# Three sums and sixteen weight slots in the expert stage, and a causal attention walked from the first token tile with 64 constant matmuls ahead of it

## The chip, the cores and the metric

One core of one Trainium2 chip runs the whole program in one launch. The metric is the device time in microseconds (us), the median of a few executions. TensorE is written PE, its weight load PEld, VectorE DVE, ScalarE ACT, GpSimd POOL, SyncE SP. The granted TensorE clock is given as a share of 2.4 GHz, so 1.00 is 2.4 GHz and 0.50 is 1.2 GHz.

## The reference, cut to what matters

Input x is 4 x 512 tokens of 256 features. Four layers follow, each as x + layernorm(layer(layernorm(x))): a delta-rule attention, a mixture of experts, a causal softmax attention, and a gated FFN with 2:4 sparsity. The two that the change touches:

```python
# mixture of experts: 64 routed experts, top 6 of each token, plus one shared
scores = softmax(x @ w_router.T);  topw, topi = top_k(scores, 6)
combine[t, topi] += topw
for e in range(64):
    routed += combine[:, e, None] * ((silu(x @ wg[e]) * (x @ wv[e])) @ wo[e])
return routed + (silu(x @ swg) * (x @ swv)) @ swo

# causal attention: 16 heads of 16, 512 tokens a batch, rope on q and k
scores = einsum(q, k) / 4;  scores[key > query] = -inf
return (softmax(scores) @ v) @ Wo.T
```

## The kernel before

The program is a chain of phases. Each phase has one block of instructions for every engine and ends in a barrier of all engines, so a phase starts when the slowest engine of the one before it is done.

**Zeros** (`phase_delta_invert`, L556 to L564). SP writes zeros over the slot buffer `xs_dram` (40 transfers) and over the second sum buffer `sum_dram[1]` (5 transfers) and a pad of the first (1). DVE meanwhile works through a serial recurrence. The zeros are first needed at the dispatch, far later.

**Dispatch** writes the shared expert's result into `sum_dram[0]` and scatters every token to its slots: 160 tiles (`XT`) of 128 slots, sorted by expert. An expert has about two tiles; the last tiles are empty.

**Experts** (`phase_experts`, L1288 to L1462) runs a software pipeline over the 160 tiles. For tile n: ACT issues the load of the 128 slots (`load`, 134.5 KB); PE transposes them (`x_part`); ACT copies them out of PSUM; PE multiplies by gate and value weights (`gv_part`, L1380); ACT and DVE form the gated product; PE transposes it (`h_part`) and multiplies by the output weights (`y_part`, L1391); DVE scales the result (`take_y`, L1438); POOL adds it to rows of a sum in DRAM with an indirect accumulating DMA (`add`, L1335). SP loads the expert's weights (608 KB, L1353) only where a tile has another expert than the one before it; it may run `NW` = 8 tiles ahead of `y_part`. Two adds to one buffer may not be in flight at once, so even tiles go to `sum_dram[0]` and odd tiles to `sum_dram[1]`, and add n waits for add n-2. That wait also gives back buffers: `y_free` is counted up there, and DVE's `find(n)` (L1458) and `take_y(n)` wait for it. There are `NB` = 4 slot buffers; ACT's `load(n)` waits until DVE's `find(n-4)` has read the old one. Every engine is in order: what stands behind a waiting instruction waits too. PE reads the weight slot's number from memory into a register inside `gv_part` and again inside `y_part`.

**Combine** (`phase_combine`, L1465 to L1498). SP loads both sums, 512 KB for each of four batches, DVE adds them and takes statistics.

**Attention** (`phase_attention`, L1674 to L1897). The work is 64 groups, one for each of 16 token tiles and 4 sets of heads. The tile's place t = 0 to 3 in its batch says how many key blocks it has, t + 1. The list `order` (L1684) goes through a batch from t = 3 down to t = 0. At step k, PE computes the scores of group k (L1812), the values of group k-4 (L1854), the turned scores of group k-2 in two halves (L1843) and the turned queries of group k-1 (L1828). Around the first three steps of each tile it also finishes an earlier tile (L1877, L1885, L1893). DVE takes maxima of the scores of group k (L1732 over earlier blocks where t > 0, L1739 over the diagonal block); the next group's scores wait for all of them. ACT takes exponentials (L1767), POOL masks them (L1720). PE's first instruction waits for the load of `wo` (L1711).

Of the kernel before, what the change touches and what calls it, by code (L numbers as in the profile page):

```python
# [13 lines left out]
F32 = mybir.dt.float32  # L14
# [26 lines left out]
NW = 8  # L41
# [494 lines left out]
def phase_delta_invert(nc, st, mkv, att, zeros, xs_dram, sum_dram, zero_sem):  # L536
# [6 lines left out]
    with ExitStack() as ctx:  # L543
# [10 lines left out]
        def _(sp):  # L554
# [5 lines left out]
            flat_ = sum_dram[1].rearrange("(p r) d -> p (r d)", p=P)  # L560
            for lo in range(0, flat_.shape[1], w):
                hi = min(lo + w, flat_.shape[1])
                sp.dma_start(flat_[:, lo:hi], zeros[:, 0:hi - lo]).then_inc(zero_sem, 16)
# [727 lines left out]
def phase_experts(nc, st, rt, xs_dram, sum_dram, zero_sem, n_zero, w_in):  # L1291
# [3 lines left out]
    NB = 4  # L1295
    YB = 8
    with ExitStack() as ctx:
# [3 lines left out]
        added = [sem(f"added{i}") for i in range(2)]  # L1301
# [23 lines left out]
        def _(pool):  # L1325
# [13 lines left out]
            pipeline(pool, XT, YB, (1, add))  # L1339
            for done in added:  # L1340
                pool.wait_ge(done, 8 * XT)
# [17 lines left out]
        def _(pe):  # L1359
# [8 lines left out]
            def x_part(n, k):  # L1368
                pe.wait_ge(ld_x[k % NB], 4 * (n - k % NB) + 16)
# [4 lines left out]

            def gv_part(n, k):
                w = slot(pe, n)
                pe.wait_ge(ld_w[k], 2 * (n - k) + 16)
# [7 lines left out]
            def y_part(n, k):  # L1385
                w = slot(pe, n)
# [9 lines left out]
            pipeline(pe, XT, NW, (3, h_part), (0, x_part), (1, gv_part), (4, y_part))  # L1396

        @block.scalar
        def _(act):
# [20 lines left out]
            pipeline(act, XT, NB, (5, take_h), (2, take_x), (0, load), (3, gate))  # L1420

        @block.vector
        def _(dve):
# [17 lines left out]
            def match(n, k):  # L1441
                dve.wait_ge(ld_x[k % NB], 4 * (n - k % NB) + 16)
# [21 lines left out]
def phase_combine(nc, st, sum_dram, yout):  # L1464

    with ExitStack() as ctx:
        sb, ps, sem = opener(nc, ctx, "cb")
        y_ok, stat, agg = (sem(n) for n in ("y", "stat", "agg"))
        ld = [[sem(f"ld{i}_{b}") for b in range(B)] for i in range(2)]
        more = sb("more", [P, NT, D])  # L1470
# [4 lines left out]
        def _(sp):  # L1475
            for b in range(B):
                for i, dst in enumerate((yout, more)):
# [3 lines left out]
            for i in range(2):  # L1481
                for b in range(B):
                    sp.wait_ge(ld[i][b], 16)

        @block.vector
        def _(dve):
            for b in range(B):
                for i in range(2):
                    dve.wait_ge(ld[i][b], 16)
                own = slice(b * TB, (b + 1) * TB)  # L1490
# [732 lines left out]
```

## Time and profile before

| | us |
|---|---|
| median of the runs | 1760.35 |
| lowest and highest of 3 runs | 1752.85, 1804.7 |
| the profiled execution | 1770.97 |
| its span, first to last instruction | 1769.2 |

The profiled execution is one of its own and lies 10.6 us above the median. Times in the trace count from the start of its span. The expert stage runs from about 657 to 1131, the combine to 1151, the causal attention from 1238 to 1525. In the whole span PE is busy 1281.2 us (72%), DVE 899.9 (51%), POOL 613.3 (35%), ACT 574.9 (32%), and the mean granted clock is 0.835. A busy PE in the records is not PE at its peak, since the ends of its matmuls are modelled. Idle time of an engine costs nothing unless that engine, or what it releases, comes last.

### The profile page before, as it was taken

What the parts mean: (1) busy time and instruction counts of PE and PEld (TensorE: products, weight loads), DVE (VectorE), ACT (ScalarE), POOL (GpSimd) and SP (SyncE); (2) the same over time, 40 slices, a digit from 0 to 9 for tenths busy, and PEclk for the clock granted to TensorE, in tenths of its full rate; (3) what the DMA queues carried; (4) which work ended last, traced back from release to release, by engine and by line L of the source; (5) the groups of instructions that cost most, each with busy time, mean ns of one, the idle gap of its engine ahead of it and who ended that gap; (6) DMA issues with size and microseconds to landing.
All of it is one profiled execution on the core that took longest, in us unless ns stands there. A gap on an engine that the chain in (4) does not pass through costs nothing. (4 is left out here: it accounts for less than half of the span.)

```text
span 1769.2 us, 51701 instructions
## 1 busy us (share of the span) xinstructions
PE 1281.2 (72%) x17016; PEld 889.7 (50%) x17018; DVE 899.9 (51%) x3047; ACT 574.9 (32%) x1508; POOL 613.3 (35%) x684
## 2 busy tenths in 40 slices
PE   4764115796455529999999999158799999389994
PEld 2454115784332216666666677136566666246663
DVE  3463794657782203444444455354455555446664
ACT  3421002433421103333333333034245445333333
POOL 0010002471217743555555566245011111234443
PEclk9855555998657759999999999669599999689997
DMA  2089870000003337888888866500000000100001
GB/s 78 11 117 66 256 304 3 1 0 6 2 24 121 133 106 180 202 204 209 205 197 197 209 116 106 122 19 1 7 2 2 2 2 2 61 12 0 0 0 48
DMA packets 114512, 147.42 MB, mean 83 GB/s; under 512 B 43008, under 2 KB 94464, under 8 KB 114176
## 3 DMA queue, kind: packets, MB, share of 16 engines
q1 hardware_dynamic: 63600, 89.60, 20.3%
q0 software_dynamic: 27648, 34.21, 11.4%
q10 hardware_dynamic: 23184, 22.57, 4.8%
q8 instruction: 47, 0.77, 0.2%
q14 instruction: 33, 0.27, 0.1%
HBM read 138.87 MB, written 67.24 MB: 116 GB/s over the span
## 5 line engine op out<-in xcount | busy, mean ns | idle before, releaser
L1335 POOL DMA_INDIRECT sum_dram<-ex_y,ex_idx x160 | 249.2, 1558 | 217.7 <-DMA sum_dram<-ex_y,ex_idx 147.9
L1380 PE MATMUL ex_p_gv<-ex_w,ex_xt 128*128 x640 | 224.6, 474 | 22.1 <-ACT ex_xt L1407 8.9
L1391 PE MATMUL ex_p_y<-ex_w,ex_ht 128*128 x640 | 165.8, 382 | 0.3 <-issue 0.3
L1380 PEld LDWEIGHTS ex_p_gv<-ex_w,ex_xt 128*128 128x128 f32 x640 | 110.3, 192 | 69.7 <-issue 36.3
L1391 PEld LDWEIGHTS ex_p_y<-ex_w,ex_ht 128*128 128x128 f32 x640 | 119.9, 190 | 46.0 <-issue 12.7
L1767 ACT ACTIVATE at_pt<-at_p_r 128x1024 f32<-128x1024 f32 (+3 forms) x128 | 90.0, 704 | 120.9 <-PE at_p_r L1843 115.5
L1720 POOL TENSOR_SCALAR_AFFINE_SELECT at_pt<-at_pt 128x512 f32<-128x512 f32 x64 | 40.8, 637 | 238.1 <-ACT at_pt L1767 238.1
L1843 PE MATMUL at_p_r<-at_q,ad_kt 32*128 32x128 f32 x1280 | 116.2, 313 | 3.3 <-DVE ad_qa L1739 3.0
L1732 DVE TENSOR_REDUCE at_off<-at_p_r 128x2 f32<-128x768 f32 (+2 forms) x96 | 66.2, 689 | 89.2 <-PE at_p_r L1812 88.8
L1281 POOL DMA_INDIRECT xs_dram<-dp_stg,dp_posu x96 | 92.6, 965 | 49.0 <-issue 24.7
L1843 PEld LDWEIGHTS at_p_r<-at_q,ad_kt 32*128 32x128 f32 x1280 | 91.1, 206 | 27.6 <-issue 16.6
L1412 ACT ACTIVATE ex_sg<-ex_p_gv 128x176 f32<-128x176 f32 x160 | 50.8, 318 | 161.6 <-PE ex_p_gv L1380 156.6
L1417 ACT ACTIVATE ex_ht<-ex_p_h 128x256 f32<-128x256 f32 x160 | 61.5, 384 | 122.9 <-PE ex_p_h L1365 120.3
L1433 DVE TENSOR_TENSOR ex_h<-ex_sg,ex_p_gv 128x176 f32<-128x176 f32 x160 | 53.5, 334 | 90.6 <-ACT ex_sg L1412 89.6
L1458 DVE SCALAR_TENSOR_TENSOR ex_idx<-ex_xs,ex_none 128x1 uint32<-128x1 f32 x160 | 25.0, 156 | 136.6 <-POOLq L1332 136.0
L1371 PE MATMUL ex_p_x<-cst,ex_xs 128*128 128x128 f32 x320 | 62.5, 278 | 37.7 <-DMA ex_xs<-xs_dram 37.5
L1438 DVE TENSOR_SCALAR ex_y<-ex_p_y,ex_score 128x256 f32<-128x256 f32 x160 | 77.1, 482 | 16.5 <-PE ex_p_y L1391 9.6
L1812 PE MATMUL at_p_r<-ad_kt,ad_qt 32*128 32x384 f32 (+3 forms) x512 | 65.9, 549 | 17.3 <-DVE ad_qa L1739 10.6
L1407 ACT ACTIVATE ex_xt<-ex_p_x 128x256 f32<-128x256 f32 x160 | 60.5, 378 | 39.5 <-PE ex_p_x L1371 39.2
L461 POOL TENSOR_TENSOR dw_tbd<-att,cst 128x256 f32<-128x256 f32 x32 | 24.1, 755 | 118.8 <-PEq L692 73.2
L2066 PE MATMUL ff_p_g<-ff_wgu,ff_xt 128*128 128x512 f32 x128 | 62.9, 615 | 0.0
L1365 PE MATMUL ex_p_h<-cst,ex_h 128*128 128x128 f32 x320 | 61.2, 273 | 0.7 <-DVE ex_h L1433 0.6
(262 smaller groups left out, 2674.8 us busy)
## 6 DMA issues: line engine op xcount, KB each, us to landing
ex_w<-in_w_x SPq DMA_DIRECT2D x160, 608.0 KB
xs_dram<-zeros SPq DMA_DIRECT2D x40, 538.0 KB, 7.4
ex_xs<-xs_dram ACTq DMA_DIRECT2D x160, 134.5 KB
kvb_dram<-kvb SPq DMA_DIRECT2D x4, 1088.0 KB
mkv<-kvb_dram SPq DMA_DIRECT2D x64, 68.0 KB
sum_dram<-ex_y,ex_idx POOLq DMA_INDIRECT x160
sum_dram<-zeros SPq DMA_DIRECT2D x4, 538.0 KB, 9.0
x_res<-in_x SPq DMA_DIRECT2D x4, 512.0 KB, 7.1
```

The source lines that it names most:

```text
L1281: pool.indirect_dma_start(xs_dram, bass.IndirectOffsetOnAxis(posu[u][:, k:k + 1], 0), stg[u][:, :], None).then_inc(scat[u], 16)
L1335: pool.indirect_dma_start(sum_dram[k % 2], bass.IndirectOffsetOnAxis(idx[k][:, 0:1], 0), y[k][:, :], None, compute_op=ALU.add).then_inc(ad ...
L1371: last = pe.transpose(p_x[k % 2][:, c * P:(c + 1) * P], xs[:, k % NB, c * P:(c + 1) * P], st.c("ident"))
L1380: last = pe.matmul(p_gv[k % 2][:, 0:2 * FE], xt[:, k % 2, c, :], w_[:, ds(w, 1), c * 2 * FE:(c + 1) * 2 * FE].rearrange("p o f -> p (o f)" ...
L1391: last = pe.matmul(p_y[k % 2][:, 0:D], ht[:, k % 2, c, :], w_[:, ds(w, 1), own].rearrange("p o f -> p (o f)"), start=c == 0, stop=c == KF - 1)
L1417: act.activation(ht[:, k % 2], p_h[k % 2][:, 0:KF * P].rearrange("p (c t) -> p c t", c=KF), ACT.Copy).then_inc(ht_ok, 1)
L1438: dve.tensor_scalar(y[k][:, :], p_y[k % 2][:, 0:D], score[:, k, :], None, ALU.mult).then_inc(y_ok, 1)
L1732: dve.tensor_reduce(off[:, k % 2, 2 * half:2 * half + 2], bank[:, :, 0:t * P], AX.X, ALU.max).then_inc(off_ok, 1)
L1767: act.activation(pt[:, i % PB, 2 * half:2 * half + 2, 0:(t + 1) * P], turned_bank(i, half)[:, :, 0:(t + 1) * P], ACT.Exp).then_inc(exp_ok, 1)
L1812: last = pe.matmul(score_bank(i, half)[:, j, 0:(t + 1) * P], ad.qt[own, m, n * P:(n + 1) * P], ad.kt[own, m, b * L:b * L + (t + 1) * P], s ...
L1843: last = pe.matmul(bank[:, j, c * P:(c + 1) * P], ad.kt[own, m, lo:lo + P], q1[own, i % QB, :], start=True, stop=True)
L2066: last = pe.matmul(bank[:, :], xt[:, u, c, :], wgu[:, c, m, j * 512:(j + 1) * 512], start=c == 0, stop=c == KD - 1)
```

## The change

Five edits in two stages. The third sum gets its own zeros, its own accumulating chain and its own load and add in the combine. The weights may be loaded 16 tiles ahead instead of 8. There are 8 slot buffers instead of 4, and ACT issues a slot load 5 steps ahead of its copy instead of 2. PE reads both weight slot numbers at the head of a step, before its first transpose. In the attention, `order` goes upward through every batch, and PE starts with 64 bf16 matmuls of constants into a PSUM tile that is overwritten later, ahead of its wait for `wo`.

```diff
-NW = 8
+NW = 16
+NS = 3
@@ zeros
-            flat_ = sum_dram[1].rearrange("(p r) d -> p (r d)", p=P)
-            for lo in range(0, flat_.shape[1], w):
...
+            for more in sum_dram[1:]:
+                flat_ = more.rearrange("(p r) d -> p (r d)", p=P)
+                for lo in range(0, flat_.shape[1], w):
...
@@ experts
-    NB = 4
+    NB = 8
     YB = 8
+    UP = YB * NS
...
-        added = [sem(f"added{i}") for i in range(2)]
+        added = [sem(f"added{i}") for i in range(NS)]
...
-            def add(n, k):
-                if not (isinstance(n, int) and n < 2):
-                    pool.wait_ge(added[k % 2], 8 * (n - k % 2))
+            def add(n, k, turns):
+
+                if not (isinstance(n, int) and n < NS):
+                    pool.wait_ge(added[k % NS], 16 * turns)
                     pool.sem_inc(y_free, 1)
                 pool.wait_ge(y_ok, n + 3)
                 pool.sem_inc(begun, 1)
-                pool.indirect_dma_start(sum_dram[k % 2], bass.IndirectOffsetOnAxis(idx[k][:, 0:1], 0), y[k][:, :], None,
-                                        compute_op=ALU.add).then_inc(added[k % 2], 16)
+                pool.indirect_dma_start(sum_dram[k % NS], bass.IndirectOffsetOnAxis(idx[k % YB][:, 0:1], 0),
+                                        y[k % YB][:, :], None, compute_op=ALU.add).then_inc(added[k % NS], 16)
...
+            def gv_slot(n, k):
+                at["gv"] = slot(pe, n)
+
+            def y_slot(n, k):
+                at["y"] = slot(pe, n)
...
-            pipeline(pe, XT, NW, (3, h_part), (0, x_part), (1, gv_part), (4, y_part))
+            pipeline(pe, XT, NW, (1, gv_slot), (4, y_slot), (3, h_part), (0, x_part), (1, gv_part), (4, y_part))
...
-            pipeline(act, XT, NB, (5, take_h), (2, take_x), (0, load), (3, gate))
+            pipeline(act, XT, NB, (8, take_h), (5, take_x), (0, load), (6, gate))
@@ combine
-                for i, dst in enumerate((yout, more)):
+                for i, dst in enumerate((yout, *more)):
...
-                dve.tensor_tensor(yout[:, own, :], yout[:, own, :], more[:, own, :], ALU.add).then_inc(y_ok, 1)
-                dve.wait_ge(y_ok, b + 1)
...
+                for i in range(1, NS):
                     dve.wait_ge(ld[i][b], 16)
+                    if b + i > 1:
+                        dve.wait_ge(y_ok, (NS - 1) * b + i - 1)
+                    dve.tensor_tensor(yout[:, own, :], yout[:, own, :], more[i - 1][:, own, :], ALU.add).then_inc(y_ok, 1)
+                dve.wait_ge(y_ok, (NS - 1) * (b + 1))
@@ attention
+    WARM = 64
...
-        order = [b * TB + t for b in range(B) for t in reversed(range(TB))]
+        order = list(range(NT))
...
         @block.tensor
         def _(pe):
+            for _ in range(WARM):
+                pe.matmul(p_m[:, 0:P], st.cb[:, 0, :], st.cb[:, 2, :], start=True, stop=True)
             pe.wait_ge(w_ld, 16)
```

## Rows read from the trace of the kernel before

**Rows 1.** Windows: us, busy (count) of PE, PEld, DVE, ACT, POOL; clock, DMA share, GB/s.
```profile
1020.00:1100.00 80.00, 80.00 (x386) 61.06 (x385) 43.31 (x225) 31.24 (x96) 50.26 (x33) 1.00 0.65 109
```
**Rows 2.** Windows of line L1391 alone (PE, PEld), four records to a tile.
```profile
680.00:1020.00 340.00, 122.89 (x473) 88.25 (x472) 0.99 0.88 203
1020.00:1100.00 80.00, 32.88 (x128) 24.21 (x128) 1.00 0.65 109
```
**Rows 3.** Waits, 620 to 1140: who for whom, total us, times, longest.
```profile
POOL sum_dram L1335 <- DMA sum_dram<-ex_y,ex_idx: 147.9, 78, 3.3
DVE ex_idx L1458 <- POOLq L1332: 136.0, 92, 4.1
...
PE ex_p_gv L1380 <- DMA ex_w<-in_w_x: 7.3, 9, 2.6
```
**Rows 4.** Timeline of POOL: start, us, line, in brackets idle before and releaser.
```profile
842.99 1.56 POOL L1335 DMA_INDIRECT sum_dram<-ex_y,ex_idx  x1 [0.30 <-issue]
846.09 1.55 POOL L1335 DMA_INDIRECT sum_dram<-ex_y,ex_idx  x1 [1.54 <-DMA sum_dram<-ex_y,ex_idx]
```
**Rows 5.** Timeline, the end of the expert stage.
```profile
1112.57 0.48 DVE L1438 TENSOR_SCALAR ex_y<-ex_p_y,ex_score 128x256 f32<-128x256 f32 x1 [0.38 <-PE ex_p_y L1391]
...
1118.60 1.55 POOL L1335 DMA_INDIRECT sum_dram<-ex_y,ex_idx  x1 [1.07 <-DMA sum_dram<-ex_y,ex_idx]
...
1123.19 1.55 POOL L1335 DMA_INDIRECT sum_dram<-ex_y,ex_idx  x1 [0.95 <-DMA sum_dram<-ex_y,ex_idx]
```
**Rows 6.** The combine: one window while it loads, and its last add in the timeline.
```profile
1136.00:1138.00 2.00, 0.00 (x0) 0.00 (x0) 0.59 (x1) 0.00 (x0) 0.00 (x0) 0.50 1.10 349
```
```profile
1147.31 1.23 DVE L1491 TENSOR_TENSOR y_first<-y_first,cb_more 128x1024 f32<-128x1024 f32 x1 [1.16 <-DMA cb_more<-sum_dram]
```
**Rows 7.** Timeline of the stage that writes the zeros: SP's last issue, DVE's last group.
```profile
249.13 1.23 SPq L564 DMA_DIRECT2D sum_dram<-zeros  x1
...
261.10 8.23 DVE L624 TENSOR_TENSOR att<-di_bank,mkv 128x512 f32<-128x512 f32 x8 [1.21 <-PE di_bank L581]
```
**Rows 8.** Windows of the attention: rest of batch 0 in two, then batches 1 to 3.
```profile
1241.40:1282.30 40.90, 34.81 (x287) 22.89 (x287) 19.96 (x70) 10.42 (x14) 2.55 (x4) 0.50 0.00 1
1282.30:1314.10 31.80, 31.49 (x466) 22.50 (x466) 16.20 (x90) 16.59 (x35) 5.74 (x9) 1.00 0.01 2
1314.10:1381.40 67.30, 64.44 (x829) 42.91 (x828) 38.28 (x165) 30.26 (x62) 10.20 (x16) 0.92 0.01 2
1381.40:1444.20 62.80, 59.86 (x825) 40.40 (x824) 38.19 (x165) 30.18 (x62) 10.20 (x16) 1.00 0.01 2
1444.20:1522.60 78.40, 72.94 (x898) 47.63 (x897) 40.18 (x170) 34.35 (x73) 12.11 (x19) 0.93 0.01 2
```
**Rows 9.** Timeline of the attention's opening.
```profile
1238.75 0.35 SPq L1711 DMA_DIRECT2D at_wo<-in_wo_a  x1
...
1241.38 2.09 PE L1812 MATMUL at_p_r<-ad_kt,ad_qt 32*128 32x512 f32 x8 [6.77 <-DMA at_wo<-in_wo_a]
```
**Rows 10.** Timeline of POOL's mask, one for a group: at half clock, at full clock.
```profile
1272.67 0.64 POOL L1720 TENSOR_SCALAR_AFFINE_SELECT at_pt<-at_pt 128x512 f32<-128x512 f32 x1 [6.93 <-ACT at_pt L1767]
...
1347.21 0.64 POOL L1720 TENSOR_SCALAR_AFFINE_SELECT at_pt<-at_pt 128x512 f32<-128x512 f32 x1 [4.33 <-ACT at_pt L1767]
```
**Rows 11.** Windows of PE: its first busy one after 1164, and the clock's rise.
```profile
1171.00:1172.00 1.00, 1.00 (x4) 0.50 0.00 0
...
1176.00:1177.00 1.00, 1.00 (x4) 0.62 0.00 0
```
**Rows 12.** Timeline of PE: scores at a change from t = 0 to t = 3; bf16 matmuls.
```profile
1448.62 1.14 PE L1812 MATMUL at_p_r<-ad_kt,ad_qt 32*128 32x512 f32 x8 [0.46 <-DVE ad_qa L1739]
```
```profile
518.35 0.63 PE L1145 MATMUL dp_p_r<-rt_cum,cst_bf 128*128 128x512 bf16 x1
518.78 0.63 PE L1146 MATMUL dp_p_r<-rt_sel,cst_bf 128*128 128x512 bf16 x1
```
**Rows 13.** Windows: the attention's last microseconds.
```profile
1516.20:1523.00 6.80, 4.21 (x24) 2.28 (x22) 1.11 (x3) 1.88 (x5) 0.60 (x1) 0.89 0.00 0
```

More of the change, by code:

```diff
@@ L1334, in add @@
                 pool.sem_inc(begun, 1)
-                pool.indirect_dma_start(sum_dram[k % 2], bass.IndirectOffsetOnAxis(idx[k][:, 0:1], 0), y[k][:, :], None,
-                                        compute_op=ALU.add).then_inc(added[k % 2], 16)
+                pool.indirect_dma_start(sum_dram[k % NS], bass.IndirectOffsetOnAxis(idx[k % YB][:, 0:1], 0),
+                                        y[k % YB][:, :], None, compute_op=ALU.add).then_inc(added[k % NS], 16)
             pool.wait_ge(zero_sem, 16 * n_zero)
-            pipeline(pool, XT, YB, (1, add))
-            for done in added:
-                pool.wait_ge(done, 8 * XT)
+            for n in range(UP):
+                add(n, n, n // NS)
+            with pool.Fori(1, XT // UP) as c:
+                for k in range(UP):
+                    add(UP * c + k, k, YB * c + k // NS)
+            for n in range(XT // UP * UP, XT):
+                add(n, n, n // NS)
+            for i, done in enumerate(added):
+                pool.wait_ge(done, 16 * len(range(i, XT, NS)))
         @block.sync
@@ L1385, in y_part @@
             def y_part(n, k):
-                w = slot(pe, n)
+                w = at["y"]
                 pe.wait_ge(ht_ok, n + 1)
@@ L1468, in phase_combine @@
         y_ok, stat, agg = (sem(n) for n in ("y", "stat", "agg"))
-        ld = [[sem(f"ld{i}_{b}") for b in range(B)] for i in range(2)]
-        more = sb("more", [P, NT, D])
+        ld = [[sem(f"ld{i}_{b}") for b in range(B)] for i in range(NS)]
+        more = [sb(f"more{i}", [P, NT, D]) for i in range(1, NS)]
         stats = sb("stats", [P, NT, 6])
@@ L1480, in _ @@
                                  ).then_inc(ld[i][b], 16)
-            for i in range(2):
+            for i in range(NS):
                 for b in range(B):
@@ L1487, in _ @@
             for b in range(B):
-                for i in range(2):
+                own = slice(b * TB, (b + 1) * TB)
+                dve.wait_ge(ld[0][b], 16)
+                for i in range(1, NS):
                     dve.wait_ge(ld[i][b], 16)
-                own = slice(b * TB, (b + 1) * TB)
-                dve.tensor_tensor(yout[:, own, :], yout[:, own, :], more[:, own, :], ALU.add).then_inc(y_ok, 1)
-                dve.wait_ge(y_ok, b + 1)
+                    if b + i > 1:
+                        dve.wait_ge(y_ok, (NS - 1) * b + i - 1)
+                    dve.tensor_tensor(yout[:, own, :], yout[:, own, :], more[i - 1][:, own, :], ALU.add).then_inc(y_ok, 1)
+                dve.wait_ge(y_ok, (NS - 1) * (b + 1))
                 for n in range(b * TB, (b + 1) * TB):
@@ L2130, in build @@
     xs_dram = nc.dram_tensor("xs_dram", (XT * P, XW), F32, kind="Internal").ap()
-    sum_dram = [nc.dram_tensor(f"sum{i}_dram", (T + P, D), F32, kind="Internal").ap() for i in range(2)]
+    sum_dram = [nc.dram_tensor(f"sum{i}_dram", (T + P, D), F32, kind="Internal").ap() for i in range(NS)]
     with ExitStack() as ctx:
```

15 lines of the change are left out of this document (8 added, 7 removed).

## The prediction

> **What bounds the kernel now.** I read the page's slices first, to see which stages are long and where the clock sags; then windows over the stages; then the waits inside the two stages that the change touches; then the timeline where a wait had to be understood.
>
> In the expert stage the last 32 tiles need no weights, PE is busy all 80 us of their window [rows 1], and 128 records of L1391 make 32 tiles, 2.50 us a tile. That is PE's floor. From 680 to 1020, with weights arriving, 473 records make 118 tiles in 340 us: 2.88 us a tile, with the DMA engines busy 0.88 at 203 GB/s [rows 2]. The difference, 0.38 us on 118 tiles or 44 us, is what this stretch can give. Who takes it: POOL waits 147.9 us for its own adds to land, and DVE's L1458 waits 136.0 us for POOL to hand buffers back, while PE waits for weights 7.3 us in all [rows 3]. L1458 stands ahead of everything else that DVE does for the next tile and gates ACT's slot loads, so the wait reaches PE. The timeline shows the rhythm: one add goes 0.30 us behind the last, the next waits for a landing [rows 4]. Two chains carry one add each and a tile needs one add, so an add's turnaround is 2 x 2.88 = 5.8 us. With nothing else on the queues it is 1123.19 - 1118.60 = 4.6 us [rows 5]. So two chains are the bound there, and close behind them are two others: the DMA engines, 0.88 x 2.88 = 2.53 us of full work a tile, and PE at 2.50.
>
> In the attention, PE is the bound at full clock: batch 2 takes 62.8 us with PE busy 59.9. Batch 0 takes 40.9 + 31.8 = 72.7 us and its first 40.9 run wholly at 0.50; batch 1 takes 67.3 at a mean clock of 0.92; batch 3 with the drain 78.4 at 0.93 [rows 8]. A group of t = 3 takes 6.93 + 0.64 = 7.6 us at the low clock and 5.0 at the high one [rows 10]: 1.5 times, not twice.
>
> **The change part by part.**
>
> *Third chain, more slots, earlier slot loads, slot numbers read at the head.* One answer: they remove waits from the same loop. Three chains at a turnaround of 5.8 us allow 1.93 us a tile; POOL's own issue allows 1.56 + 0.30 = 1.86 [rows 4]. Both are under 2.50, so the adds leave the path. Late next is the DMA. I take it at 0.975 of full, 2.53 / 0.975 = 2.60 us a tile: above the 0.88 seen, below the 1.10 that the share reaches when only plain loads run [rows 6]. That gives 118 x (2.88 - 2.60) = -33 us. The bounds: -44 where PE's floor is met, 0 where the throughput stays at 203 GB/s. The slot numbers at the head save only sequencer waits under running matmuls, since PE is full without them in rows 1: 0. Slot loads start five steps early; they are hidden, and in the start they cost: four more slot loads of 134.5 KB go out ahead of the first weights, 0.54 MB at 349 GB/s [rows 6], 1.5 us, of which I take +1 (0 to +3).
>
> The Trainium skill (DMA: Bandwidth & Descriptors, Queues, rings and completion order) says that all queues share the same engines, which take turns between them packet by packet, so a third chain adds no engine. It speaks against the change; by it alone the stretch could end at 2.53 us a tile, -41. The trace agrees so far that the share is already 0.88.
>
> *The drain.* DVE has the last tile's result at 1112.57 + 0.48 = 1113.05 and POOL issues the last add at 1123.19, since every add waits for the one two before [rows 5]. Without that wait the adds of the last tiles leave at POOL's 1.86 us; with one still in the queue at 1113.05 the last leaves near 1115.5: -7.5 us (0 to -8).
>
> *The combine.* 2.1 MB more at 349 GB/s [rows 6] is +6.0 us. DVE's two adds of 1.23 us a batch stay under the 4.5 us that a batch's three loads take (1.57 MB), so only the last could show: +6.0 to +7.3. I take +6.
>
> *Zeros.* Five more issues of 1.23 us behind 249.13 end SP near 256.6. DVE's last group ends at 269.3 [rows 7], so the recurrence covers them, and their landing too; the buffer is needed 250 us later. 0; uncovered it would be +6.
>
> *The 64 matmuls.* bf16 matmuls of 512 columns start 0.43 us apart at the low clock [rows 12], so 128 columns take 0.107 us. After 1171 the clock rose within 5 to 6 us of a busy PE [rows 11]; taking 4.6 us from PE's free moment near 1238.3 (SP's first issue is at 1238.75), 43 matmuls are slow and 21 take half, 5.7 us in all, to 1244.0. The scores start at 1241.38 now, held by `wo` [rows 9]. So most of it is covered, the rest is +2.6 us (+3.7 if all 64 are slow). What is queued behind it is the whole stage.
>
> *The order upward, at full clock.* PE's work is the same, 4 x 59.9 = 239.6. Going down, each change from t = 0 to t = 3 leaves PE waiting for DVE's maxima over four blocks while its own light groups are soon done [rows 12], 2.9 us a batch [rows 8]. Going up, a light group follows a heavy one, PE has the heavy group's turned scores and values to do, and DVE's chain is covered; only t = 1 steps leave some tenths: 1.5 us a batch, 6 in all. The low-clock stretches in batches 1 and 3, 67.3 - 62.8 = 4.5 us each, follow those waits and should go with them. The opening has little to do on four light groups, about 3 us of bubbles. The end is heavier: the last group is t = 3, its exponentials, mask and values come on top of the 2.6 us that PE idles at the end now [rows 13], 8.5 us. Sum 239.6 + 6 + 3 + 8.5 = 257 against 281.2, the sum of rows 8: -24 us. It falls to -5 where the opening runs at the low clock.
>
> **Sum:** -33 + 1 - 7.5 + 6 + 0 + 2.6 - 24 = -55 us. Against the profiled execution, 1770.97, that is 1716; it lies 10.6 us above the median, so by the median 1760.35 - 55 = 1705.
>
> **The rivals.**
>
> *The clock falls again in the opening.* The scores of four light groups leave PE idle more than half of its first 4 us. For it: the low stretches of batches 1 and 3 follow windows in which PE was only partly busy. Against: from the third group on PE has turned scores and values to do. Price: the part of batch 0 before t = 3, some 37 us at full clock, takes 1.5 times as long, +19: 1724. The Trainium skill (TensorE: Matmul & The Clock Gate, HAM oscillation) warns that gaps in PE's work let the clock go back to half; rows 8 agree.
>
> *The DMA is the bound already.* If three adds in flight only stretch every transfer, the stretch stays at 2.88 us a tile. For it: 0.88 busy, and 5.8 us against 4.6 for an add under load. Against: the engines move 349 GB/s in the combine and 203 here, and POOL and DVE wait, which a full DMA would not need. Price +33: 1738.
>
> *Slower.* The same contention, past its turning point: with the turnaround of an add above 3 x 2.88 = 8.6 us three chains are slower than two are now. At 10.2 us a tile takes 3.4 us, 118 x 0.52 = +61 in place of -33, in sum +39: 1799. Against: the load adds 1.2 us now, it would have to add 5.6.
>
> *It does nothing in the attention and the first gain halves:* covered by the first two together, +19 + 33: 1757.
>
> **How the numbers follow.** My forecast 0.60; the clock falls 0.19; DMA bound 0.13; both 0.04; slower 0.04. The forecast's own range is 1688 to 1722 (PE's floor and full cover below, 2.70 us a tile above). The range of all, leaving out at most 2 in 10, is 1685 to 1740. A difference of about 2%, 35 us, is what a measurement of this kernel can tell from none, so faster means below 1725. Faster: 0.57 of the forecast, 0.11 of the clock rival, 0.04 of the DMA rival, 0.72. Slower: 0.04. Within 2%: 0.24.
>
> **What the profile would show.** Right: in the weights' stretch 2.5 to 2.65 us a tile, DMA share above 0.93, POOL waiting for DVE and not for DMA, L1458 hardly waiting; the last add within 4 us of the last result; combine 6 us longer; attention with the clock at 1.00 from about 1243 on, no stretch at 0.50 between batches, first scores to last result in 257 us. Wrong: a share above 0.95 with 2.8 us a tile (DMA), a clock of 0.50 after 1248 (the opening), waits of the slot loads or of PE for weights that were not there.

## The result, and the profile after

The changed kernel takes 1802.36 us (median of 4 runs, 1801.08 to 1804.21) against 1762.18 us before (now 4 runs, 1752.85 to 1804.7): a ratio of 1.0247 with a 95% interval of 1.0204 to 1.029. The kernel has a slower state with a lower granted clock, to which the 1804.7 belongs; such runs are left out of every ratio here. It is slower by about 40 us. The forecast was 1705 in a range of 1685 to 1740, so it had the sign wrong and the range missed by 62 us. The profiled execution took 1803.21 us (span 1801.4), 32.2 above the profiled one before; where these 32 us lie can be read stage by stage from the first transfer that SP issues in each:

| stretch, from issue to issue | before | after | difference |
|---|---|---|---|
| start to the first expert weight | 660.2 | 661.4 | +1.2 |
| experts, to the first load of the combine | 471.6 | 503.8 | **+32.2** |
| combine, to the load of the next stage | 34.9 | 40.4 | +5.5 |
| next stage, to `wo` of the attention | 72.1 | 72.0 | -0.1 |
| attention, to the first load of the FFN | 301.1 | 294.6 | -6.5 |

The expert stage was to win 39.5 us in all and lost 32. Everything else together is near zero.

**Tiles and waits of the expert stage.** Windows of the line of `y_part` (L1409 now; PE, PEld, clock, DMA share, GB/s), and the waits from 620 to 1180, against [rows 2, 3]:

```profile
680.00:1020.00 340.00, 115.32 (x432) 85.07 (x432) 0.95 0.80 186
```
```profile
POOL sum_dram L1339 <- DVE ex_y L1456: 218.0, 128, 19.8
...
PEld ex_p_gv L1398 <- issue: 73.1, 57, 5.8
PE ex_p_gv L1398 <- DMA ex_w<-in_w_x: 58.3, 28, 5.6
...
POOL sum_dram L1339 <- DMA sum_dram<-ex_y,ex_idx: 23.2, 23, 2.0
...
DVE ex_y L1456 <- POOLq L1336: 0.6, 1, 0.6
```

432 records are 108 tiles in 340 us, 3.15 us a tile, where 118 tiles went through before. The adds did leave the path, as forecast: POOL's waits for landings fell from 147.9 to 23.2 us and DVE's wait for buffers from 136.0 to 0.6. But DMA share and throughput fell too, to 0.80 and 186 GB/s, so the DMA engines are not what holds the stage. PE now waits for its weights, 58.3 us where it was 7.3, although 16 slots should have them there 16 tiles early. The prediction had named that wait as a sign of being wrong.

**SP.** SP may issue the load of tile n once `y_part` of tile n-8 is done, or of n-16 in the changed kernel. So its lead is counted against `y_part`. The timeline of SP gives the count of weight loads issued up to 900, before and after; the windows give the matmuls of `y_part` in the same time (L1391, now L1409), four records to a tile. Two rows are of before, then two of after:

```profile
660.25 237.32 SPq L1353 DMA_DIRECT2D ex_w<-in_w_x  x86
```
```profile
655.00:900.00 245.00, 82.36 (x316) 59.16 (x316) 0.97 0.84 195
```
```profile
661.45 236.86 SPq L1363 DMA_DIRECT2D ex_w<-in_w_x  x78
```
```profile
655.00:900.00 245.00, 77.72 (x292) 57.54 (x292) 0.92 0.77 182
```

Before, 86 loads were issued and 79 tiles were through `y_part`: 7 ahead, where 8 are allowed. After, it is 78 and 73: 5 ahead, where 16 are allowed. `gv_part`, which uses the weights first, runs three tiles ahead of `y_part`, so for it SP is only 2 tiles ahead now, and 3 to 4 before. Before, SP did reach its limit now and then; this is the row of its waits in the stage:

```profile
SPq L1353 <- PE ex_p_y L1391: 8.0, 8, 3.3
```

In the changed kernel its lead stays at 7 tiles or fewer from 680 to 1020. So the 16 slots could bring nothing, and SP itself is late. Two issues around one stop, and the records of the loop's own line on SP (L151: the count up, the branch, the first instruction of the next pass), all of the changed kernel:

```profile
701.71 0.35 SPq L1363 DMA_DIRECT2D ex_w<-in_w_x  x1
```
```profile
L151 SPq COMPARE_BRANCH  x1: 53/53/53, 702.5 to 702.5; - x1
L151 SPq FUSED_REGOPS  x1: 59/59/59, 708.3 to 708.3; - x1
```
```profile
710.78 0.10 SPq L1363 DMA_DIRECT2D ex_w<-in_w_x  x1
```

The branch back to the loop's head starts at 702.5 and the next instruction at 708.3. In between SP shows nothing, and two loads that stand 2.5 to 3.5 us apart elsewhere stand 9.1 us apart here. The load at 710.78 is the 17th. PE's 17th tile starts 0.3 us behind it, and the 18th waits again, for the landing of weights that left SP at 713.88:

```profile
711.09 1.45 PE L1398 MATMUL ex_p_gv<-ex_w,ex_xt 128*128 x4 [1.46 <-DMA ex_w<-in_w_x]
...
717.98 2.71 PE L1398 MATMUL ex_p_gv<-ex_w,ex_xt 128*128 x4 [4.12 <-DMA ex_w<-in_w_x]
```

The same records of the kernel before have 0.2 us between branch and next instruction. `NW` is also the unrolling of SP's loop (`pipeline(sp, XT, NW, ...)`): one pass leaves 138 records on SP before and 274 after. The page's table of queues has a trace of it; this is the row of before, then of after:

```profile
q14 instruction: 33, 0.27, 0.1%
```
```profile
q14 instruction: 81, 0.66, 0.1%
```

These are packets of 8192 B of instructions, 48 more in the whole run. Most of them come as five in each pass of SP's loop. Of the first five, two start inside the stop, at 705.9 and 706.2, and the others at 709.7, 712.2 and 734.6. The Trainium skill (Vector Engine (DVE) Microarchitecture Reference, Instruction fetch and dispatch) says that an instruction is 64 bytes wide, by which such a packet would be 128 instructions, an estimate; the rows show the packets, not what is in them.

**The end of the stage.** The last result of DVE, at 1152.61 + 0.48, and POOL's last add, against [rows 5]:

```profile
1152.61 0.48 DVE L1456 TENSOR_SCALAR ex_y<-ex_p_y,ex_score 128x256 f32<-128x256 f32 x1 [0.38 <-PE ex_p_y L1409]
```
```profile
1156.43 1.55 POOL L1339 DMA_INDIRECT sum_dram<-ex_y,ex_idx  x1 [0.30 <-issue]
```

3.3 us apart, where they were 10.1: -6.8, forecast -7.5. The stage is longer in spite of it.

**Combine and zeros**, against [rows 6, 7]:

```profile
1165.24 0.41 SPq L1496 DMA_DIRECT2D y_first<-sum_dram  x1
...
1186.69 1.23 DVE L1512 TENSOR_TENSOR y_first<-y_first,cb_more 128x1024 f32<-128x1024 f32 x1 [0.15 <-DMA cb_more<-sum_dram]
```
```profile
258.04 1.25 SPq L566 DMA_DIRECT2D sum_dram<-zeros  x1
...
263.02 8.23 DVE L626 TENSOR_TENSOR att<-di_bank,mkv 128x512 f32<-128x512 f32 x8 [1.21 <-PE di_bank L583]
```

First issue to the end of the last add takes 1187.92 - 1165.24 = 22.7 us. Before it was 1148.54 - 1131.81 = 16.7, so +6.0, as forecast. SP is done with the zeros at 259.3 and DVE's group ends at 271.3: still covered.

**The attention.** Timeline of its opening and windows (PE, PEld, DVE, ACT, POOL; clock, DMA share, GB/s), against [rows 8, 9]:

```profile
1277.69 5.05 PE L1824 MATMUL at_p_m<-cst_bf 128*128 128x128 bf16 x64 [4.19 <-PEq L118]
1282.67 0.50 PE L1836 MATMUL at_p_r<-ad_kt,ad_qt 32*128 32x128 f32 x8
1284.20 0.50 PE L1836 MATMUL at_p_r<-ad_kt,ad_qt 32*128 32x128 f32 x8 [1.02 <-DVE ad_qa L1761]
```
```profile
1282.70:1286.00 3.30, 1.51 (x26) 1.01 (x27) 1.87 (x16) 0.98 (x2) 0.00 (x0) 1.00 0.00 0
1286.00:1288.00 2.00, 1.87 (x27) 1.33 (x23) 0.93 (x8) 1.51 (x4) 0.18 (x1) 0.83 0.00 0
1288.00:1341.00 53.00, 53.00 (x392) 32.21 (x392) 24.15 (x104) 15.93 (x34) 6.83 (x11) 0.50 0.00 1
...
1344.00:1420.00 76.00, 74.55 (x1038) 50.54 (x1034) 45.82 (x195) 37.98 (x74) 12.10 (x19) 1.00 0.01 2
```

The 64 matmuls take 5.05 us and lift the clock to 1.00. The scores start 5.0 us behind SP's first issue, 2.6 before: +2.4 us. Then PE is busy 1.51 of 3.3 us, each light group waiting for DVE's maxima, and the clock falls behind 1287 and stays at 0.50 for more than 53 us. This is the rival that had 0.19. After that the clock holds at 1.00 until 1553, two microseconds before the last result, without the low stretches of batches 1 and 3. From first score to last result: 1282.7 to 1555.5 = 272.8 us, where it was 281.7. The section on the attention tells how much of that is chance.

### The profile page after: what moved, and what is told of

Same layout as the page of the kernel before. It is cut to its first block and busy times, and to the rows that moved or that the text cites. A ratio compares the mean times of both kernels' runs of the same rounds, so it can differ in the third digit from the quotient of the medians.

```text
span 1801.4 us, 51547 instructions
## 1 busy us (share of the span) xinstructions
PE 1296.2 (72%) x17080; PEld 903.5 (50%) x17082; DVE 900.8 (50%) x3051; ACT 574.6 (32%) x1508; POOL 613.2 (34%) x684
## 5 line engine op out<-in xcount | busy, mean ns | idle before, releaser
L1398 PE MATMUL ex_p_gv<-ex_w,ex_xt 128*128 x640 | 232.2, 487 | 59.5 <-DMA ex_w<-in_w_x 58.3
L1409 PE MATMUL ex_p_y<-ex_w,ex_ht 128*128 x640 | 170.3, 390 | 0.0
L1398 PEld LDWEIGHTS ex_p_gv<-ex_w,ex_xt 128*128 128x128 f32 x640 | 114.7, 200 | 105.1 <-issue 73.1
L1409 PEld LDWEIGHTS ex_p_y<-ex_w,ex_ht 128*128 128x128 f32 x640 | 125.5, 196 | 44.6 <-issue 3.5
L1789 ACT ACTIVATE at_pt<-at_p_r 128x256 f32<-128x256 f32 (+3 forms) x128 | 90.0, 704 | 117.8 <-PE at_p_r L1867 114.1
L1754 DVE TENSOR_REDUCE at_off<-at_p_r 128x2 f32<-128x256 f32 (+2 forms) x96 | 66.1, 689 | 61.5 <-PE at_p_r L1836 61.1
L1836 PE MATMUL at_p_r<-ad_kt,ad_qt 32*128 32x256 f32 (+3 forms) x512 | 64.0, 536 | 4.0 <-DVE ad_qa L1761 2.6
L1761 DVE CUSTOM_DVE_ANT_0 at_junk<-at_p_r,cst,at_off 128x128 bf16<-128x128 f32 x192 | 59.8, 349 | 3.4
```

The lines of the kernel that those rows point to most:

```text
L1398: last = pe.matmul(p_gv[k % 2][:, 0:2 * FE], xt[:, k % 2, c, :], w_[:, ds(w, 1), c * 2 * FE:(c + 1) * 2 * FE].rearrange("p o f -> p (o f)" ...
L1409: last = pe.matmul(p_y[k % 2][:, 0:D], ht[:, k % 2, c, :], w_[:, ds(w, 1), own].rearrange("p o f -> p (o f)"), start=c == 0, stop=c == KF - 1)
L1754: dve.tensor_reduce(off[:, k % 2, 2 * half:2 * half + 2], bank[:, :, 0:t * P], AX.X, ALU.max).then_inc(off_ok, 1)
L1789: act.activation(pt[:, i % PB, 2 * half:2 * half + 2, 0:(t + 1) * P], turned_bank(i, half)[:, :, 0:(t + 1) * P], ACT.Exp).then_inc(exp_ok, 1)
L1836: last = pe.matmul(score_bank(i, half)[:, j, 0:(t + 1) * P], ad.qt[own, m, n * P:(n + 1) * P], ad.kt[own, m, b * L:b * L + (t + 1) * P], s ...
```

## The experiments

Each run is compared with the kernel before on the same chip, which had medians of 1762 to 1770 us; ratios carry their 95% intervals. "Stage" is the expert stage from SP's first weight to SP's first load of the combine in the profiled execution, "attention" from the load of `wo` to the first load of the FFN.

| run | what it is | us | ratio | stage | attention |
|---|---|---|---|---|---|
| e1 | after, 8 weight slots | 1752.27 | 0.9925 | 452.7 | 289.5 |
| e2 | e1, PE's loop of 16 | 1739.09 | 0.9847 | 452.7 | 282.8 |
| e3 | before, PE's loop of 16 | 1771.12 | 1.0025 | 472.1 | 306.4 |
| e4 | e1, fill in 4 steps | 1740.92 | 0.9846 | 454.2 | 285.7 |
| e5 | e1, SP's loop of 16 | 1801.72 | 1.0201 | 502.0 | 296.6 |
| e6 | after, SP's loop and lead of 8 | 1752.07 | 0.9956 | 451.1 | 296.6 |
| e9 | after, with a branch hint | 1741.61 | 0.9885 | 446.9 | 291.7 |
| e7 | e1, light SP | 1719.19 | 0.9712 | 417.6 | 296.7 |
| e8 | before, light SP | 1764.34 | 0.9987 | 464.2 | 289.7 |
| e14 | e7, 4 slot buffers | 1736.59 | 0.9819 | 436.7 | 294.6 |
| e10 | e7, attention of before | 1733.2 | 0.9792 | 417.7 | 300.7 |
| e12 | e7, without the 64 matmuls | 1715.39 | 0.9672 | 416.9 | 293.5 |
| e11 | e7, batch 0 downward | 1708.2 | 0.9631 | 417.1 | 284.8 |
| e13 | e7, fill in 16 steps | 1705.67 | 0.9654 | 417.5 | 283.9 |
| e15 | e11, fill in 8 steps | 1706.08 | 0.965 | 417.6 | 284.8 |

### Is it the 16 slots, and is it PE's loop?

My first suspect was PE, whose loop also grew to 16 tiles. Four runs:

```diff
e1:            -NW = 16
               +NW = 8
e2, on e1:     -pe.wait_ge(ld_w[k], 16 // NW * (n - k) + 16)
               +pe.wait_ge(ld_w[k % NW], 16 // NW * (n - k % NW) + 16)
               -pipeline(pe, XT, NW, ...)
               +pipeline(pe, XT, 16, ...)
e3:            the same edit on the kernel before
```

> The changed kernel with 8 weight slots in place of 16, and with them PE's and SP's expert loops unrolled by 8 tiles again; the third sum, 8 slot buffers, slot numbers at the head and the new attention stay. Loop-length theory (PE stops once a pass of its 16-tile loop to fetch instructions) and weight-depth theory (loads 16 tiles ahead crowd the DMA) both expect the regular stops of 4 to 5 us to go and the expert stage, 504 us from first weight issue to combine, to fall to about 440: some 1740 us in all. A theory that the slot numbers at the head stall PE expects no change, 1800.

> The same with 8 weight slots and SP's loop of 8 tiles, but PE's expert loop unrolled by 16 tiles. Loop-length theory: the stops come back once every 16 tiles, instruction packets on their queue rise again from about 46 to 80 or more, expert stage near 500 us, some 1795 to 1802 us. Weight-depth theory: no stops, the same as with 8 and 8, about 1740.

> The kernel before with one edit: PE's expert loop unrolled by 16 tiles instead of 8. Loop-length theory: nine stops of 4 to 5 us and a low clock behind each, partly in the shade of the waits for the adds: 1780 to 1805 us against 1762. Weight-depth theory and slot-number theory: no change, 1762.

e1 took 1752.27 us, ratio 0.9925 [0.9884, 0.9965], and its stage 452.7: with 8 slots 51 us of the stage are gone. The expectation had gone further, to a stage of 440 and 1740 us. e2 and e3 did not slow down, at 1739.09 (0.9847 [0.9774, 0.992]) and 1771.12 (1.0025 [0.9978, 1.0072]), with stages equal to those of e1 and of before. I had expected 1795 or so for e2. **The theory of PE's loop fell.** The instruction packets on q14 did not rise either: 35 in e1 and e2, 33 in e3 and before. e1 and e2 differ by 13 us in their medians without differing in the stage; in their profiled executions the attention differs by 6.7 us and the start of the stage by 5.2. More on the attention below.

### SP's loop

What is left of `NW` is SP's loop and the depth of the ring. e5 has the long loop on 8 slots, e6 the short loop on 16. e9 keeps the slots, the lead and SP's loop of 16 tiles and adds a hint that names the branch back ahead of time; its first pass stands ahead of the loop, which leaves eight taken branches of nine.

```diff
e5, on e1:     -cond=new).then_inc(ld_w[k], 16)
               +cond=new).then_inc(ld_w[k % NW], 16)
               -pipeline(sp, XT, NW, (0, load))
               +pipeline(sp, XT, 16, (0, load))
e6, on after:  +LA = 8
               -sp.sem_inc(y_ps, NW)
               +sp.sem_inc(y_ps, LA)
               -pipeline(sp, XT, NW, (0, load))
               +pipeline(sp, XT, LA, (0, load))
               (PE's loop, the semaphores and the other counts of y_ps go by LA too)
e9, on after:  -pipeline(sp, XT, NW, (0, load))
               +for n in range(NW): load(n, n)
               +with nc.Fori(0, XT // NW - 1, engines=[mybir.EngineType.SP], hint_back_edge=True) as c:
               +    for k in range(NW): load(NW * c + (NW + k), k)
```

> The kernel with three sums and 8 weight slots (1752 us), with one thing put back: SP's weight loop is unrolled by 16 again, still with 8 slots and 8 tiles of lead. Theory of SP's loop: in the changed kernel SP's branch back to the head of its 16-tile body is followed by 5.1 to 6.0 us without a record, with an 8-tile body by 0.2 us, and SP's way through a tile takes 2.5 us at least, the same as PE's floor, so SP has no lead to lose and PE waits. This run then has nine stops and takes 1790 to 1805, expert stage 495 to 505. Rival, the depth of 16 tiles of weights (too many transfers at once, more slots to share): no stops, 1745 to 1758, stage 453.

> The changed kernel with its 16 weight slots, but SP's loop of 8 tiles, 8 semaphores and a lead of 8 tiles. Theory of SP's loop: 1740 to 1758, stage about 453, gap behind SP's branch 0.2 us. Rival, something in 16 slots themselves (longer tensor, other addresses): 1790 to 1805.

> The changed kernel whole (16 slots, SP's loop of 16 tiles, lead 16), with one addition: an instruction at the head of each pass of SP's loop that names the branch back ahead of time. Theory of SP's loop, the stop being the fetching of the loop's head only when the branch is taken: the 5 to 6 us behind SP's branch shrink below 2 us, time 1745 to 1775. Rival, the stop comes from something else at the 16th tile (a semaphore or a slot taken again): the gap stays over 5 us and the time at 1800.

e5 took 1801.72 us, 1.0201 [1.0116, 1.0285], stage 502.0. e6 took 1752.07, 0.9956 [0.9913, 1.0], stage 451.1. e9 took 1741.61, 0.9885 [0.9808, 0.9962], stage 446.9, a little below the band of the expectation. Records from branch to branch and the time from SP's taken branch to its next record in the expert stage, both worked out from the trace's records:

```
          records a pass   us behind each taken branch
before    138              0.23 (first 0.28)
after     274              5.75 5.26 6.03 5.51 5.14 5.86 5.44 5.62 3.75
e5        274              5.44 5.04 5.22 5.79 5.82 5.31 5.13 5.40 3.72
e6        138              0.23 (first 0.28)
e9        275              0.18 (first 0.20)
```

The same in the rows of e9's loop line, the branch and the first instruction behind it, which is the hint:

```profile
L1368 SPq BRANCH_PREFETCH_HINT  x2: 36/46/55, 698.3 to 743.3; - x2
...
L1368 SPq COMPARE_BRANCH  x1: 73/73/73, 743.1 to 743.1; - x1
```

The page of e5 has 81 packets on q14 again, that of e6 has 35 and that of e9 38. The body of e9 has the same records as that of the changed kernel, and the hint on top. So it is shown: the loop body of 16 tiles on SP costs 5 to 6 us at a taken branch (3.7 at the last), nine branches sum to 48.4 us in the changed kernel and 46.9 in e5, and naming the branch ahead takes it away. The 16 slots themselves cost nothing and, with SP 5 to 7 tiles ahead of `y_part`, bring nothing that can be told apart (446.9 in e9 and 451.1 in e6, against 452.7 with 8).

That SP reads the body anew from memory in each pass is what the packets speak for; the records don't name it. The hint does more than bring the reading forward. In e9 one packet stands at 743.1, the first taken branch, and the next at 1085.5, so the seven other taken branches go by without one. Why is not shown.

### SP's way through a tile

e1 is only 19 us shorter in the stage than the kernel before, and its 340 us hold 495 / 4 = 124 tiles, 2.74 us each, not the 2.60 forecast. PE still waited 21.0 us for weights in it. Its SP shows why. Here are 15 loads at the end of the stage, where most move no data and nothing is waited for, and three groups of one tile's records:

```profile
1062.36 35.63 SPq L1363 DMA_DIRECT2D ex_w<-in_w_x  x15
```
```profile
L1359 SPq TENSOR_LOAD <-rt_new x1: 266/266/266, 702.3 to 702.3; - x1
L1359 SPq FUSED_REGOPS  x1: 152/152/152, 702.6 to 702.6; - x1
L1359 SPq SEQ_ASSERT  x1: 18/18/18, 702.8 to 702.8; - x1
```

14 steps in 35.5 us are 2.5 us a tile of SP's own instructions: three reads of a table, each with a range test behind it, address arithmetic, the issue. It equals PE's floor of 2.50. While weights arrive, a pass of 8 tiles takes SP of e1 about 22 us from branch to branch, 2.75 us a tile, without a wait for PE, and PE keeps the same pace, 2.74. An engine with nothing to spare can't get ahead. It was so before: there too most passes took 21.6 to 22.4 us, and only a few, in which SP waited for PE, took more. From SP's first weight issue to its last e1 is 7.3 us shorter than the kernel before (432.0 against 439.3), and the other 11.6 of its 19 us lie behind the last issue. e7 leaves the range tests out, e8 does it in the kernel before.

```diff
-e = sp.value_load(rt.erow[0:1, ds(n, 1)], min_val=0, max_val=NE)
-new = sp.value_load(rt.new[0:1, ds(n, 1)], min_val=0, max_val=1)
-w = slot(sp, n)
+e, new, w = (nc.s_assert_within(sp.value_load(row[0:1, ds(n, 1)]), 0, most,
+                                skip_runtime_bounds_check_because="...")
+             for row, most in ((rt.erow, NE), (rt.new, 1), (rt.slot, NW - 1)))
```

> Three sums, 8 slots (1752 us), with SP's three table reads of a tile (expert, new, slot) done without the range test that follows each one; the values are the same. SP's way through a tile should fall from 2.5 to 2.75 us to about 1.8. Theory that SP is the bound once the third sum is there: weights are issued up to 8 tiles ahead, PE stops waiting for them, and the stage falls from 453 to 420 to 440 (DMA at 2.53 us a tile or PE at 2.50), the kernel to 1715 to 1740. Rival, the DMA engines are the bound at 2.7 us a tile whatever SP does: stage 448 to 455, 1745 to 1755.

> The kernel before (two sums, 8 slots, old attention) with only SP's table reads made lighter, as in the run of three sums that took 1719 us. If the two add chains are a bound of their own at 2.88 us a tile, as the prediction said, little is won: expert stage 458 to 472 against 471.6, time 1745 to 1770. Rival, SP's way through a tile was the bound all along and the third sum is needless: stage 418 to 428, 1705 to 1725.

e7 took 1719.19 us, 0.9712 [0.959, 0.9834], stage 417.6, 2 us below the band of the expectation. SP's first 9 issues, the loads issued up to 900 with the records of `y_part` in the same time, SP's waits for `y_part`, and two windows, all of e7. The loads of weights end sooner here (from 960 to 1000 the queues move 155 GB/s only), so the window to 960 is the one with weights arriving throughout:

```profile
658.53 15.70 SPq L1363 DMA_DIRECT2D ex_w<-in_w_x  x9
```
```profile
658.53 241.63 SPq L1363 DMA_DIRECT2D ex_w<-in_w_x  x100
```
```profile
655.00:900.00 245.00, 94.44 (x368) 69.92 (x368) 0.97 0.91 230
```
```profile
SPq L1363 <- PE ex_p_y L1409: 70.4, 147, 0.8
```
```profile
680.00:1020.00 340.00, 340.00 (x1644) 261.26 (x1643) 169.91 (x959) 133.60 (x411) 212.64 (x137) 1.00 0.90 216
680.00:960.00 280.00, 280.00 (x1355) 215.18 (x1354) 140.10 (x791) 110.16 (x339) 175.09 (x113) 1.00 0.93 233
```

SP needs about 1.9 us a tile now. It is 8 tiles ahead of `y_part`, all that 8 slots allow, and waits for it at nearly every tile. PE is busy 280.00 of 280 us: it sits on its floor, with weights arriving, at 2.48 us a tile (451 records of L1398 in that window). The DMA share is 0.93 at 233 GB/s. So the DMA engines did not hold the stage even at PE's floor. Their 0.88 x 2.88 = 2.53 us a tile was no fixed amount of work either, as 0.93 x 2.48 is 2.31.

e8 took 1764.34, 0.9987 [0.993, 1.0043], stage 464.2: without the third chain a light SP brings 7 us. Two bounds lay on top of each other in the kernel before. Lifting the adds alone, with the buffers, gives 452.7, SP alone 464.2, both 417.6: 19 and 7 us off the 471.6, and 54 together. The slot numbers at the head go with the adds in these runs and were not tried alone.

### The slot buffers

```diff
e14, on e7:    -NB = 8
               +NB = 4
               -pipeline(act, XT, NB, (8, take_h), (5, take_x), (0, load), (6, gate))
               +pipeline(act, XT, NB, (5, take_h), (2, take_x), (0, load), (3, gate))
```

> Three sums, 8 weight slots, light SP (1719 us), with 4 slot buffers and ACT's loads 2 steps ahead as before. It tells what the buffers bring beside the third sum. If they are worth nothing, as the prediction said, stage 416 to 420, 1715 to 1722. Rival: with PE at its floor the loads of xs come too late, as in the run of two sums with light SP, where PE waited 11 times and PEld 16 times for them: stage 425 to 440, 1728 to 1745.

1736.59 us, 0.9819 [0.9731, 0.9906], stage 436.7, within the bands of the rival. With 4 buffers PE waits 7 times for slots instead of once (36.4 us, 30.2 of them at the start of the stage):

```profile
PE ex_p_x L1381 <- DMA ex_xs<-xs_dram: 36.4, 7, 30.2
```

PE's waits of this kind beyond the first are only 6.2 us, while the stage is 19 longer, so most of it comes in another way; ACT, which issues loads behind its copies, is the candidate, and this wasn't followed. The buffers and the earlier loads are worth 19 us once SP is fast, where the prediction gave them no price of their own. The start of the stage tells the other side: PE's first product comes 3.9 us behind SP's first weight issue in e14, as in the kernel before (3.6), and 6.0 us behind it in e7.

### The attention

On e7, four variants:

```diff
e10: order downward in every batch, WARM removed
e12: WARM removed only
e11: -order = list(range(NT))
     +order = [*reversed(range(TB)), *range(TB, NT)]
e4, on e1, behind scores(k) for k < 4, into a tile written later:
e13 for i < 16 and e15 (on e11) for i < 8, in queries(i) ahead of its transpose:
     +for _ in range(16):
     +    pe.matmul(p_m[:, 0:P], st.cb[:, 0, :], st.cb[:, 2, :], start=True, stop=True)
```

> The kernel with 8 weight slots, and in the attention 16 more bf16 matmuls of constants behind the scores of each of the first four groups, into a PSUM tile not yet in use. If PE's idle shares between 1283 and 1287 are what let the clock fall, it stays at 1.00 and the attention loses its 54 us at half clock: 15 to 20 us less than with 8 weight slots alone. If the clock falls for another reason (the light t = 0 and t = 1 groups as such), it falls some us later and little changes.

> Three sums, 8 slots, light SP (1719 us), with the attention as it was before: order downward, no 64 matmuls. It gives the worth of the attention's change. The trace of the changed kernel has 6.5 us less between the loads that open and close that stage than the kernel before: 1722 to 1730 by that. If the upward order is worth the predicted 24 us once it isn't masked, 1740 to 1745.

> Three sums, 8 slots, light SP, 64 matmuls first, and the order upward in batches 1 to 3 but downward in batch 0, so that the opening has the heavy groups. Theory: the clock fell 5 to 7 us after the matmuls because four light groups wait for DVE's maxima and leave PE idle more than half the time; with the heavy groups it stays at 1.00 and the stage wins 10 to 20 us: 1700 to 1710. Rival, it falls with any opening of this pipeline, since values and turned scores only join in from group 2 and 4 on: 1715 to 1730, clock 0.50 for 24 to 55 us.

> Three sums, 8 slots, light SP, order upward, without the 64 matmuls. If they buy nothing because the clock falls again behind them, it takes the same or 2 to 3 us less: 1714 to 1720. If the short high stretch behind them shortens the low one: 1722 to 1735.

> Three sums, 8 slots, light SP, upward order (1719 us), with 16 bf16 matmuls of constants of 128 columns in each of the first 16 steps of the attention, into a place that the step overwrites. The clock theory: the upward order was sized right at full clock and lost its gain because the clock fell behind the first 64 matmuls. With PE kept busy it stays at 1.00 through batch 0; at 1.00 the fill itself takes 16 x 16 x 0.053 = 14 us at most, part of it under DVE's waits. Stage between its two loads 275 to 288 instead of 297, time 1700 to 1712. Rival, the clock falls all the same, since other work than idle gaps decides: then the fill only costs, up to 27 us at 0.50, stage 300 to 320, 1725 to 1745.

> The candidate for the fastest: three sums, 8 slots, light SP, batch 0 downward (1708 us) and the fill of 16 matmuls in the first 8 steps. Clock theory: no fall behind 1.00 in the opening, of 17 us at 0.50 now, at 1.5 times the time that is 6 us, less up to 7 for the fill: 1700 to 1710. Rival, it falls all the same: 1712 to 1725.

e10 took 1733.2 (0.9792 [0.9749, 0.9836]), e12 1715.39 (0.9672 [0.9635, 0.9708]), e11 1708.2 (0.9631 [0.9598, 0.9663]), e13 1705.67 (0.9654 [0.9575, 0.9733]), e15 1706.08 (0.965 [0.9572, 0.9729]), e4 1740.92 (0.9846 [0.9777, 0.9916]). Windows of the openings, first e12 (no matmuls), then e11 (heavy groups first), then e13 (filled); the columns are those of the windows above:

```profile
1188.00:1196.00 8.00, 2.89 (x29) 2.08 (x29) 1.89 (x17) 1.43 (x2) 0.02 (x1) 0.50 0.12 33
1196.00:1252.00 56.00, 55.85 (x421) 34.29 (x423) 25.90 (x112) 17.11 (x38) 6.98 (x11) 0.50 0.00 1
```
```profile
1203.00:1209.00 6.00, 2.49 (x18) 0.71 (x17) 3.57 (x11) 0.22 (x1) 0.00 (x0) 1.00 0.00 0
1210.00:1226.00 16.00, 14.27 (x114) 10.14 (x118) 9.51 (x33) 4.79 (x7) 1.27 (x2) 0.50 0.00 1
```
```profile
1194.00:1200.00 6.00, 4.98 (x81) 4.08 (x80) 2.80 (x24) 1.95 (x4) 0.00 (x0) 0.99 0.01 3
1200.00:1260.00 60.00, 59.65 (x890) 44.35 (x890) 34.77 (x143) 27.08 (x51) 8.88 (x14) 1.00 0.01 2
1260.00:1456.00 196.00, 188.65 (x2608) 126.95 (x2603) 115.99 (x490) 94.83 (x188) 31.71 (x50) 1.00 0.01 2
```

These times need a measure of chance. The runs of e7 that its ratio uses took 1701.98 to 1722.11 us. Its unchanged attention stage is 282.8 to 296.7 in the eight profiled executions that have it (mean 292.9), and the attention of before is 289.7 to 306.4 in four (e8, e10, before, e3; mean 299.5). So the attention's change as handed in brings about 7 us in the mean, which is less than either scatter, and e11, e12, e13 and e15 can't be told from e7 by their times alone. e10 is slower than e11 and e12, which ran beside it, clear of their intervals.

Only e13 holds the clock: 1.00 from the end of the 64 matmuls to the end of the stage. From first score to last result it takes 1194.84 to 1455.60 = 260.8 us, its 256 filling matmuls included. The forecast for the order at full clock was 257. In e11 the first two heavy groups leave PE busy 2.49 of 6 us, and the clock falls there too, but for 17 us only; the median came out 11.0 lower, within the expectation, while its reason did not hold. e4's fill ended with the fourth step and the clock fell behind it, for 24 us; it is 11 us below e1, short of the 15 expected, and no better than e2, which has no fill and fell for 24 us too. e15 still fell once, for 7 us. What e13's fill buys is regularity: its four runs lie within 4.3 us, and it takes 283.9 us for the stage, where e2 had 282.8 by chance without it.

No gain from the 64 matmuls on their own is seen: without them (e12) the stage is 3.2 us shorter, the median 3.8, and e12 ran at 0.50 from the stage's start to 1252, as e7 did from 1197 to 1255. Without them and with the order of before (e10) the stage is 4.0 us longer than in e7. The medians of e10 and e7 stand 14 us apart, between the two bands of the expectation; e10's profiled execution is its fastest, so the other 10 us can't be placed.

The Trainium skill (TensorE: Matmul & The Clock Gate, HAM oscillation) says that waits between bursts of matmuls let the clock gate fall back to half rate, and advises to keep PE fed. e13 agrees with it: with the light steps filled the clock stayed at 1.00, where in e7 it stood at 0.50 for 58 us.

## Why the prediction was wrong

**The step that failed** is "One answer: they remove waits from the same loop", the first term, -33. It took the 16 slots as part of that answer and gave them no price. But `NW` also sets the unrolling of SP's loop, and the longer body cost 48.4 us at nine branches; e5 shows +49.3 in the stage against e1 from that alone. I had costed what the edit issues and not the engine's code that issues it. No row of the kernel before shows such a stop, so the size could not be known; that SP's loop doubled could be.

**The second miss is in the same term.** "Late next is the DMA", at 2.60 us a tile, was wrong. Late next was SP, at 2.75 us of its own a tile in this stretch. The prediction took the 7.3 us that PE waited for weights [rows 3] as the price of the weights. That was so while the adds held PE back at 2.88, but it did not say how little SP had in hand. What a pass of SP's loop takes would have said it: two neighbouring starts of the loop in the kernel before are 22.3 us apart for 8 tiles.

```profile
L150 SPq FUSED_REGOPS  x2: 59/59/59, 680.1 to 702.4; - x2
```

With an 8-tile loop the adds' removal gave 2.74 us a tile and 19 us, drain included, instead of 39.5. With both bounds off, the stage won 54, more than the bound of -44 and the drain's 7.5 allowed: PE's floor with weights arriving is 2.48, not 2.50.

**By its other steps:**
- Three chains take the adds off the path: right, waits 147.9 to 23.2 and 136.0 to 0.6.
- The drain, -7.5: measured -6.8. The combine, +6: +6.0. The zeros, 0: covered.
- The slot buffers, 0: wrong once SP is fast, 19 us (e14). In the changed kernel they had nothing to give, since SP held the stage.
- Start, +1: the first product comes 667.96 - 661.45 = 6.5 us behind SP's first issue, before 663.88 - 660.25 = 3.6. That is +2.9, the upper end of the bounds. With 4 buffers back it is 3.9 us (e14), which speaks for the slot loads ahead of the weights as the cause.
- The 64 matmuls, 5.7 us and +2.6: 5.05 us and +2.4 in this execution. In most other runs with them, where the clock rose later, the scores start 6.0 to 6.6 us behind SP's issue, +3.4 to +3.9, the prediction's price for all 64 at the low clock.
- The slot numbers at the head, 0: not tried alone.
- The order upward, -24: -8.9 measured, since the clock fell. The size at full clock is borne out (260.8 with the filling against 257, the filling's own part unknown), and so is the vanishing of the low stretches in batches 1 and 3. Its "against", that PE has enough to do from the third group on, did not save the clock, which fell within that time. The rival's price, +19, would leave the order -5; it left -8.9.
- DMA bound and "slower" by contention of adds: both fell. The share fell to 0.80 and POOL hardly waited; e7 then reached PE's floor with three chains. "Slower" had 0.04, on a mechanism that did not occur; the one that did was not among the rivals.

## What to carry to other kernels

Before giving an issuing engine more room, count how far ahead it really is: transfers issued less tiles done, by the same counter that its own wait reads. If that is under what the buffers allow, more buffers bring nothing. Then read its own instructions for one item where it waits for nobody. If they take as long as the pace you hope for, the issuing engine is the next bound. A constant that is both a buffer count and an unrolling changes code length too; look for the gap behind each loop's branch, engine by engine. Where two bounds lie near each other, removing one shows little (19 or 7 us here) and both show 54. If PE is raised to full clock by extra matmuls, look at the light steps behind them: here the clock fell there again until they were filled too.

## What the runs showed of the hardware that I had not expected

- A loop body of 274 records on SP stops 5 to 6 us at the branch, one of 138 records 0.2 us, and one of 275 with a branch hint 0.2 us, almost without instruction packets. PE's loop of 16 tiles, longer still (600 records a pass, weight loads and matmuls counted apart), showed no such cost in e2 and e3. Why PE is spared was not tried.
- Reading three table values, testing their range and issuing one conditional load takes SP 2.5 us; without the tests about 1.9.
- TensorE at 0.50 did not rise although it was wholly busy: 53.00 of 53.00 us in the changed kernel, 57.39 of 58 in e7, but only 24 us in e2, with the same attention. A window of e7's low stretch, then of e2's:

```profile
1197.00:1255.00 58.00, 57.39 (x435) 35.44 (x437) 26.96 (x121) 18.26 (x39) 6.97 (x11) 0.50 0.01 1
```
```profile
1237.00:1260.00 23.00, 23.00 (x179) 13.47 (x177) 11.46 (x53) 7.16 (x17) 3.82 (x6) 0.50 0.00 1
```

What ends such a stretch stays open. Equal code differs by up to 14 us in this stage (282.8 to 296.7 in e1, e2, e5, e6 and e7), the shorter the stretch at 0.50 the less time: 24 us of it go with 282.8 (e2), 41 with 289.5 (e1), 58 with 296.7 (e7). The medians of e1 and e2 probably differ for the same reason.
